# Expert stage of a decoder layer: token rows loaded as 32 by 32 squares and transposed on VectorE instead of TensorE

## The chip, the cores and the metric

The kernel runs on one core of a Trainium2 chip. The metric is the device time of one execution in microseconds, median of the runs. A profiled execution gives the trace. The engines are PE (TensorE), DVE (VectorE), ACT (ScalarE), POOL (GpSimd) and SP (SyncE, which here only issues DMAs); the name with a q behind it (SPq) is the engine's queue, in which register instructions and DMA issues are listed.

## What is computed

A decoder layer in float32 on 128 sequences of 64 tokens with 128 features: self-attention with a convolution over heads, cross-attention, and a layer of 8 experts of which each token uses two. The changed stage is the last of these. Cut to it, the reference is:

```
scores = x @ gate_w.T
mult1, mult2, idx = _sparse_mixer_top2(scores, JITTER_EPS)
out = jnp.zeros_like(x)
for e in range(E):
    w_tok = mult1 * (idx[:, 0] == e) + mult2 * (idx[:, 1] == e)
    h = jax.nn.silu(x @ w1[e].T) * (x @ w3[e].T)
    out = out + w_tok[:, None] * (h @ w2[e].T)
x = _layernorm(x + out, axis=-1)
```

x has 8192 rows of 128 features, w1 and w3 are 512 by 128 for each expert, w2 is 128 by 512.

## The kernel before, in words

Five functions run one after the other: `prepare`, `self_attention`, `cross_attention`, `experts` and `combine`. Each opens a block in which every engine has its own program, and the engines meet only through semaphores.

`cross_attention` ends by writing each token's row twice to a DRAM table `rows`, once for each expert that it chose, in a region per expert. A row of the table has 130 floats: 128 features, the token's weight for that expert (its gate), and the number of the row of `results` to which the product goes. Its last act is the making of two lists on the chip: `tile_row` (at which row of the table each tile of 128 rows starts) and `tile_weights` (which expert's weights it uses). There are 135 tiles (NT).

`experts` works through these 135 tiles. Its loop (`skewed`, line 39) runs a body for step i on every engine; `stage(i, lag, NT)` gives the tile which a part of the body works on, i minus its lag. Loading and transposing have lag 0, the hidden products lag 2 (HID), the output product lag 3 (OUT). The first 16 steps are unrolled, then a loop runs bodies of eight steps (one for each of the 8 slots of the row buffers), then the rest is unrolled: 112 tiles are loaded inside the loop and 23 outside. In a step:

- SP (line 1366) reads the tile's start from `tile_row` into a register, waits until the slot's row buffer is free (semaphore `y_sb`, seven tiles back), and issues one DMA of 128 rows by 130 floats into `f_row` (line 1370).
- PE (lines 1397 to 1435) runs four products of w1 with the transposed tile `f_xT` (line 1408), four of w3 (line 1413), then the transpose of the tile just loaded, as a product with the identity (line 1400), then four products of the hidden values with w2 (line 1422).
- ACT copies w2 of the tile's expert (line 1447), applies silu to the first products (line 1452), and copies the transposed tile from PSUM to `f_xT` (line 1442).
- DVE multiplies silu with the second products (line 1477), copies w1 and w3 of the tile's expert (line 1470), takes the row numbers out of `f_row` (line 1482), and scales the output by the gate (line 1484).
- POOL sends the 128 scaled rows to `results` with an indirect DMA (line 1384).

Each engine takes its instructions in the order in which they are written. `combine` then loads `results` (line 1533) once all of them are there.

Of the kernel before, what the change touches and what calls it, by code (L numbers as in the profile page):

```python
# [11 lines left out]
ALU = mybir.AluOpType  # L12
# [4 lines left out]
B, S, D = 128, 64, 128  # L17
H, DH, KS = 16, 8, 3
E, F = 8, 512
TOP = 2  # L20
WT = 128
ROWS = B * S + WT
NT = TOP * B * S // WT + E - 1
RW = D + 2
P = 128
# [7 lines left out]
def need(engine, semaphore, value):  # L33

    if not (isinstance(value, int) and value <= 0):
        engine.wait_ge(semaphore, value)  # L36
# [21 lines left out]
def stage(i, lag, units):  # L58

    u = i - lag  # L60
    if isinstance(i, int) and not 0 <= u < units:
        return None
    return u
# [1265 lines left out]
def experts(nc, ps, consts, rows, results, w_all, tile_row, tile_weights):  # L1329

    FC = F // P
    SLOTS = 8
    HID, OUT = 2, 3
    with ExitStack() as ctx:
        def tile(name, shape, dt=F32):
            return ctx.enter_context(nc.sbuf_tensor("f_" + name, shape, dt))

        def sem(name):
            return ctx.enter_context(nc.semaphore("f_" + name))

        row = [tile(f"row{s}", [P, RW]) for s in range(SLOTS)]
        place = [tile(f"place{s}", [P, 1], U32) for s in range(SLOTS)]
        y = [tile(f"y{s}", [P, D]) for s in range(SLOTS)]
        w13 = [tile(f"w13_{p}", [P, 2, F]) for p in range(2)]
        w2 = [tile(f"w2_{p}", [P, F]) for p in range(2)]
        xT = [tile(f"xT{p}", [P, P]) for p in range(2)]
# [2 lines left out]
        nought, gate = tile("nought", [P, 1]), tile("gate", [P, 1])  # L1349
        landed = [sem(f"landed{s}") for s in range(SLOTS)]  # L1350
        scattered = [sem(f"scattered{s}") for s in range(SLOTS)]
        x_mm, xT_sb, w13_copied, w2_copied = sem("x_mm"), sem("xT_sb"), sem("w13_copied"), sem("w2_copied")
        h1_mm, h3_mm, silu_done, hidden_done = (sem(n) for n in ("h1_mm", "h3_mm", "silu", "hidden"))
        y_mm, y_sb, opened = sem("y_mm"), sem("y_sb"), sem("opened")
        ps_1 = [ps[:, n, :] for n in range(2)]
        ps_3 = [ps[:, 2 + n, :] for n in range(2)]
        ps_y = [ps[:, 4 + n, 0:D] for n in range(2)]
        ps_x = [ps[:, 6 + n, 0:P] for n in range(2)]
        block = ctx.enter_context(nc.Block())

        def run(engine, body):
            skewed(engine, NT, OUT, 2 * SLOTS, body, turn=SLOTS)

        @block.sync
        def _(sp):
            def body(i, s):
                if (t := stage(i, 0, NT)) is not None:
                    at = sp.value_load(tile_row[0:1, bass.ds(t, 1)], min_val=0, max_val=E * ROWS)
                    need(sp, y_sb, t - SLOTS + 1)
                    sp.dma_start(row[s][:], rows[bass.ds(at, WT), :]).then_inc(landed[s], 16)  # L1370

            run(sp, body)

# [20 lines left out]

        @block.tensor
        def _(pe):
            def x_transpose(t, s):
                pe.wait_ge(landed[s], 2 * (t - s) + 16)
                need(pe, xT_sb, t - 1)
                nc.tensor.transpose(ps_x[s % 2], row[s][:, 0:D], consts["ident"][:]).then_inc(x_mm, 1)  # L1400

            def hidden_products(j, p):
                pe.wait_ge(xT_sb, j + 1)
                pe.wait_ge(w13_copied, j + 1)
                need(pe, silu_done, j - 1)
                for f in range(FC):
                    cols = slice(f * P, (f + 1) * P)
                    last = nc.tensor.matmul(ps_1[p][:, cols], w13[p][:, 0, cols], xT[p][:], start=True, stop=True)  # L1408
                last.then_inc(h1_mm, 1)
                need(pe, hidden_done, j - 1)  # L1410
                for f in range(FC):
                    cols = slice(f * P, (f + 1) * P)
                    last = nc.tensor.matmul(ps_3[p][:, cols], w13[p][:, 1, cols], xT[p][:], start=True, stop=True)  # L1413
                last.then_inc(h3_mm, 1)

            def output_products(k, p):
                pe.wait_ge(hidden_done, k + 1)
                pe.wait_ge(w2_copied, k + 1)
                need(pe, y_sb, k - 1)
                for f in range(FC):  # L1420
                    cols = slice(f * P, (f + 1) * P)
                    last = nc.tensor.matmul(ps_y[p], hidden[p][:, cols], w2[p][:, cols],  # L1422
                                            start=(f == 0), stop=(f == FC - 1))
                last.then_inc(y_mm, 1)

            def body(i, s):
                t, j, k = stage(i, 0, NT), stage(i, HID, NT), stage(i, OUT, NT)
                if j is not None:
                    hidden_products(j, s % 2)
                if t is not None:  # L1430
                    x_transpose(t, s)
                if k is not None:
                    output_products(k, (s + 1) % 2)

            run(pe, body)

        @block.scalar
        def _(act):
            def copy_xT(t, p):
                act.wait_ge(x_mm, t + 1)  # L1440
                need(act, h3_mm, t - 1)
                nc.scalar.copy(xT[p][:], ps_x[p]).then_inc(xT_sb, 1)

            def fetch_w2(j, p):
                at = act.value_load(tile_weights[0:1, bass.ds(j, 1)], min_val=0, max_val=(E - 1) * 3 * F)
                need(act, y_mm, j - 1)
                nc.scalar.copy(w2[p][:], w_all[:, bass.ds(at + 2 * F, F)]).then_inc(w2_copied, 1)  # L1447

            def silu_of(j, p):
                act.wait_ge(h1_mm, j + 1)  # L1450
                need(act, hidden_done, j - 1)
                nc.scalar.activation(silu[p][:], ps_1[p], ACT.Silu).then_inc(silu_done, 1)  # L1452

            def body(i, s):
                t, j = stage(i, 0, NT), stage(i, HID, NT)
                if j is not None:
                    fetch_w2(j, s % 2)
                    silu_of(j, s % 2)
                if t is not None:
                    copy_xT(t, s % 2)  # L1460

            run(act, body)

        @block.vector
        def _(dve):
            def fetch_w13(t, p):

                at = dve.value_load(tile_weights[0:1, bass.ds(t, 1)], min_val=0, max_val=(E - 1) * 3 * F)
                need(dve, h3_mm, t - 1)
                nc.vector.tensor_copy(w13[p][:].rearrange("p m f -> p (m f)"),  # L1470
                                      w_all[:, bass.ds(at, 2 * F)]).then_inc(w13_copied, 1)

            def multiply(j, p):
                dve.wait_ge(silu_done, j + 1)
                dve.wait_ge(h3_mm, j + 1)
                need(dve, y_mm, j - 1)
                nc.vector.tensor_tensor(hidden[p][:], ps_3[p], silu[p][:], ALU.mult).then_inc(hidden_done, 1)  # L1477

            def scale(k, s):

                need(dve, scattered[s], 2 * (k - s))
                nc.vector.tensor_copy(place[s][:], row[s][:, D + 1:D + 2])
                dve.wait_ge(y_mm, k + 1)
                nc.vector.tensor_scalar(y[s][:], ps_y[s % 2], row[s][:, D:D + 1], None, ALU.mult).then_inc(y_sb, 1)  # L1484

            def body(i, s):
                t, j, k = stage(i, 0, NT), stage(i, HID, NT), stage(i, OUT, NT)
                if j is not None:
                    multiply(j, s % 2)
                if t is not None:  # L1490
                    fetch_w13(t, s % 2)
                if k is not None:
                    scale(k, (s - OUT) % SLOTS)

            run(dve, body)


# [164 lines left out]
```

## Time and profile before

| | us |
|---|---|
| median of 3 runs (1210.39 to 1213.65) | 1210.86 |
| the profiled execution's own time | 1213.57 |
| its span, from the first to the last instruction | 1211.8 |

| engine | busy, us | share of the span | instructions |
|---|---|---|---|
| PE | 1041.6 | 86% | 9255 |
| PEld | 774.0 | 64% | 9255 |
| DVE | 844.0 | 70% | 2225 |
| ACT | 718.7 | 59% | 1335 |
| POOL | 583.6 | 48% | 801 |

PEld is TensorE's loading of weights, which overlaps its products. Register instructions, waits and the issuing of DMAs are not counted as busy, so SP has no row in the second table: what it does is seen only in the list of its queue's instructions. The time beside the span (1213.57 against 1211.8) is the start and end of the execution. The expert stage runs from about 768 us to about 1153 us of the span. A row of a view gives the line, the engine, the operation, and `out<-in` by the program's names.

### The profile page before, as it was taken

How to read it: one execution, taken by the hardware profiler on the slowest of the kernel's cores; microseconds unless marked ns; L12 is line 12 of the kernel's file. 1: busy time of each engine (PE TensorE's matmuls, PEld its weight loads, DVE VectorE, ACT ScalarE, POOL GpSimd, SP SyncE). 2: the span in 40 equal slices, each digit the busy share in tenths (PEclk: the TensorE clock that was granted, in tenths of full speed). 3: DMA queues.
4: the chain of work that ended last, by engine and by line, in shares of the span. 5: the costliest groups of instructions: out<-in, count | busy, mean ns of one | idle time of the engine just before them, and what ended most of it. 6: DMA issues, size and time to landing. Idle time of an engine off the chain costs nothing. (4 is left out here: it accounts for less than half of the span.)

```text
span 1211.8 us, 29519 instructions
## 1 busy us (share of the span) xinstructions
PE 1041.6 (86%) x9255; PEld 774.0 (64%) x9255; DVE 844.0 (70%) x2225; ACT 718.7 (59%) x1335; POOL 583.6 (48%) x801
## 2 busy tenths in 40 slices
PE   2699999999999999676776751599999999999977
PEld 1355555555555555445554530599999999999923
DVE  1789899989999999327666666266666666666548
ACT  1688888888888888355654541355555555555400
POOL 1555555555555554103776677344444444444424
PEclk9899999999999999787777765699999999999979
DMA  3101010101010100021211112111111111111167
GB/s 73 36 10 37 10 36 9 35 9 35 9 35 9 35 0 1 2 61 36 67 62 59 36 46 63 44 50 47 48 46 46 47 47 46 45 48 46 36 191 225
DMA packets 76950, 55.09 MB, mean 45 GB/s; under 512 B 11206, under 2 KB 71760, under 8 KB 76896
## 3 DMA queue, kind: packets, MB, share of 16 engines
q1 hardware_dynamic: 56704, 33.13, 9.9%
q0 software_dynamic: 8416, 16.93, 4.2%
q10 hardware_dynamic: 11776, 4.36, 1.3%
q8 instruction: 27, 0.44, 0.2%
q14 instruction: 27, 0.22, 0.1%
HBM read 32.68 MB, written 22.16 MB: 45 GB/s over the span
## 5 line engine op out<-in xcount | busy, mean ns | idle before, releaser
L539 DVE SCALAR_TENSOR_TENSOR near<-ps,c_cw,near 128x512 f32<-128x512 f32 x256 | 177.2, 742 | 28.8 <-ACT near L445 28.8
L1477 DVE TENSOR_TENSOR f_hidden<-ps,f_silu 128x512 f32<-128x512 f32 x135 | 93.4, 692 | 131.5 <-ACT f_silu L1452 113.5
L1384 POOL DMA_INDIRECT results<-f_y,f_place x135 | 134.8, 998 | 33.8 <-POOL f_gate L1382 20.0
L305 PE MATMUL ps<-near,qT 128*64 128x512 f32 x512 | 138.0, 617 | 10.0 <-DVE near L547 10.0
L907 POOL DMA_INDIRECT rows<-row,to x128 | 125.5, 980 | 43.1 <-issue 42.8
L1408 PE MATMUL ps<-f_xT,f_w 128*128 128x128 f32 x1080 | 144.4, 277 | 0.0
L1413 PE MATMUL ps<-f_xT,f_w 128*128 128x128 f32 x1080 | 143.8, 276 | 0.0
L1422 PE MATMUL ps<-f_w,f_hidden 128*128 128x128 f32 x1080 | 142.7, 275 | 0.0
L1447 ACT COPY f_w<-w_all 128x512 f32 x135 | 83.6, 619 | 97.1 <-PE ps L1422 95.3
L199 POOL TENSOR_TENSOR near<-kpad,c_cw 128x1024 f32<-128x1024 f32 x64 | 121.7, 1923 | 35.7 <-ACT kpad L426 35.7
L1408 PEld LDWEIGHTS ps<-f_xT,f_w 128*128 128x128 f32 x1080 | 133.1, 194 | 0.0
L1413 PEld LDWEIGHTS ps<-f_xT,f_w 128*128 128x128 f32 x1080 | 132.6, 193 | 0.0
L1422 PEld LDWEIGHTS ps<-f_w,f_hidden 128*128 128x128 f32 x1080 | 131.2, 192 | 0.1
L1382 POOL TENSOR_TENSOR f_gate<-f_nought 1x1 f32<-1x1 f32 x135 | 24.7, 183 | 192.6 <-DVE f_y L1484 192.5
L1470 DVE COPY f_w<-w_all 128x1024 f32 x135 | 94.1, 697 | 32.1 <-issue 29.2
L305 PE MATMUL ps<-far,qT 128*64 128x384 f32 x512 | 105.1, 489 | 0.0
L445 ACT ACTIVATE near<-kpad,c_cwb,c_cw 128x512 f32<-128x512 f32 x128 | 97.4, 809 | 2.3
L1452 ACT ACTIVATE f_silu<-ps 128x512 f32<-128x512 f32 x135 | 80.6, 597 | 24.9 <-PE ps L1408 23.1
L463 ACT COPY probsT<-ps 128x512 f32<-128x512 f32 x128 | 74.3, 581 | 34.1 <-PE ps L317 34.0
L458 ACT ACTIVATE probs<-probs 128x1024 f32<-128x1024 f32 x64 | 67.4, 1053 | 33.6 <-DVE probs L561 32.8
L555 DVE TENSOR_REDUCE top<-ps 128x16 f32<-128x1024 f32 x64 | 77.6, 1213 | 13.8 <-PE ps L305 13.8
L328 PEld LDWEIGHTS ps<-vbd,probsT 128*64 128x64 f32 x2048 | 71.8, 140 | 22.9 <-issue 20.1
(203 smaller groups left out, 1920.8 us busy)
## 6 DMA issues: line engine op xcount, KB each, us to landing
f_row<-rows SPq DMA_DIRECT2D x135, 65.0 KB, 1.8
c_parts<-results SPq DMA_DIRECT2D x16, 512.0 KB, 4.7
staged<-in_L_ffn_w SPq DMA_DIRECT2D x24, 256.0 KB, 4.1
x_in<-in_x SPq DMA_DIRECT2D x16, 256.0 KB, 2.9
ctx_in<-in_ctx SPq DMA_DIRECT2D x16, 256.0 KB, 2.9
out<-c_done ACTq DMA_DIRECT2D x16, 256.0 KB, 4.1
results<-f_y,f_place POOLq DMA_INDIRECT x135, 2.3
rows<-row,to POOLq DMA_INDIRECT x128, 2.3
```

The costliest lines, as they stand in the source:

```text
L199: return nc.gpsimd.tensor_tensor(to[half][:, :, j:j + 2, :], kpad[p][:, :, t:t + S].unsqueeze(2).to_broadcast([P, NB, 2, S]), consts["cw"] ...
L305: last = nc.tensor.matmul(ps_s[s][64 * b:64 * b + 64, 0:columns], qT[p][:, (BT * s + b) * S:(BT * s + b + 1) * S], keys[half][:, BT * s + ...
L445: nc.scalar.activation(near[half][:, :, j, :], kpad[p][:, :, 0:S], ACT.Identity, bias=consts["cwb"][:, o:o + 1], scale=consts["cw"][:, o, ...
L539: nc.vector.scalar_tensor_tensor(out=near[half][:, :, j, :], in0=ps_k, scalar=consts["cw"][:, o, 1:2], in1=near[half][:, :, j, :], op0=ALU ...
L907: pool.indirect_dma_start(rows, bass.IndirectOffsetOnAxis(to[p][:, t, n:n + 1], 0), row[p][:, t, n, :], None).then_inc(scattered[p], 16)
L1384: pool.indirect_dma_start(results, bass.IndirectOffsetOnAxis(place[s][:, 0:1], 0), y[s][:], None, bounds_check=last_place, oob_is_err=Fals ...
L1408: last = nc.tensor.matmul(ps_1[p][:, cols], w13[p][:, 0, cols], xT[p][:], start=True, stop=True)
L1413: last = nc.tensor.matmul(ps_3[p][:, cols], w13[p][:, 1, cols], xT[p][:], start=True, stop=True)
L1422: last = nc.tensor.matmul(ps_y[p], hidden[p][:, cols], w2[p][:, cols], start=(f == 0), stop=(f == FC - 1))
L1447: nc.scalar.copy(w2[p][:], w_all[:, bass.ds(at + 2 * F, F)]).then_inc(w2_copied, 1)
L1470: nc.vector.tensor_copy(w13[p][:].rearrange("p m f -> p (m f)"), w_all[:, bass.ds(at, 2 * F)]).then_inc(w13_copied, 1)
L1477: nc.vector.tensor_tensor(hidden[p][:], ps_3[p], silu[p][:], ALU.mult).then_inc(hidden_done, 1)
```

## The change

A tile's 128 by 128 features are no longer loaded with one DMA. Four DMAs bring 32 columns each: DMA j takes columns 32j to 32j+31 of all 128 rows and puts them on partitions 32j to 32j+31, in runs of 32 floats (128 bytes), so that each 32 by 32 square stands where the transposed tile has it, but is not itself transposed. A fifth DMA brings the last two columns, gate and row number, into `f_row`, which shrinks to two floats. DVE then transposes all 16 squares with one instruction into `f_xT`. The transpose on PE, the copy on ACT, the PSUM buffers `ps_x` and the semaphore `x_mm` are gone. SP waits for `xT_sb` in addition to `y_sb` before it loads into a slot again.

```
-        row = [tile(f"row{s}", [P, RW]) for s in range(SLOTS)]
+        squares = [tile(f"squares{s}", [P, P // SQ, SQ]) for s in range(SLOTS)]
+        row = [tile(f"row{s}", [P, TOP]) for s in range(SLOTS)]
...
                     at = sp.value_load(tile_row[0:1, bass.ds(t, 1)], min_val=0, max_val=E * ROWS)
                     need(sp, y_sb, t - SLOTS + 1)
-                    sp.dma_start(row[s][:], rows[bass.ds(at, WT), :]).then_inc(landed[s], 16)
+                    need(sp, xT_sb, t - SLOTS + 1)
+                    part = rows[bass.ds(at, WT), :].rearrange("(i r) c -> r i c", r=SQ)
+                    for j in range(D // SQ):
+                        sp.dma_start(squares[s][SQ * j:SQ * j + SQ, :, :],
+                                     part[:, :, SQ * j:SQ * j + SQ]).then_inc(landed[s], 16)
+                    sp.dma_start(row[s][:], rows[bass.ds(at, WT), D:D + TOP]).then_inc(landed[s], 16)
...
-            def x_transpose(t, s):
-                pe.wait_ge(landed[s], 2 * (t - s) + 16)
-                need(pe, xT_sb, t - 1)
-                nc.tensor.transpose(ps_x[s % 2], row[s][:, 0:D], consts["ident"][:]).then_inc(x_mm, 1)
...
-            def copy_xT(t, p):
-                act.wait_ge(x_mm, t + 1)
-                need(act, h3_mm, t - 1)
-                nc.scalar.copy(xT[p][:], ps_x[p]).then_inc(xT_sb, 1)
...
+            def turn(t, s):
+                dve.wait_ge(landed[s], 10 * (t - s) + 80)
+                need(dve, h3_mm, t - 1)
+                nc.vector.transpose(xT[s % 2][:], squares[s][:].rearrange("p i c -> p (i c)")).then_inc(xT_sb, 1)
...
-                nc.vector.tensor_copy(place[s][:], row[s][:, D + 1:D + 2])
+                nc.vector.tensor_copy(place[s][:], row[s][:, 1:2])
...
                     fetch_w13(t, s % 2)
+                    turn(t, s)
```

In the program's order of instructions the change shows at three places. The names are the tiles' with `f_` ahead; ISA stands for register instructions, and what an instruction waits for stands in brackets.

On SP, inside the loop, this is what one tile issues before (its start is read by TENSOR_LOAD):

```order
L1368 ISA
L1368 TENSOR_LOAD tile_row
L1368 ISA x2
L36 REGISTER_ALU
L1370 ISA [waits f_y_sb]
L1370 DMA f_row<-rows 128x130
```

And this is the same stretch now, from the wait on:

```order
L36 REGISTER_ALU
L1376 ISA [waits f_xT_sb,f_y_sb]
L1376 DMA f_squares<-rows 32x4x32
L1376 ISA
L1376 DMA f_squares<-rows 32x4x32
L1376 ISA
L1376 DMA f_squares<-rows 32x4x32
L1376 ISA
L1376 DMA f_squares<-rows 32x4x32
L1378 ISA
L1378 DMA f_row<-rows 128x2
```

One pair of register instruction and DMA has become five, each DMA with a register instruction of its own ahead of it.

On DVE, one step of the loop before:

```order
L1477 TENSOR_TENSOR f_hidden<-ps,f_silu 128x512 [waits f_y_mm,f_h3_mm,f_silu]
L1468 TENSOR_LOAD tile_weights
L1468 ISA x2
L1470 ISA [waits f_h3_mm]
L1470 COPY f_w_0<-w_all 128x1024
L1482 CAST f_place<-f_row 128x1
L1484 TENSOR_SCALAR f_y<-ps,f_row 128x128 [waits f_y_mm]
```

And the same step now:

```order
L1475 TENSOR_TENSOR f_hidden<-ps,f_silu 128x512 [waits f_y_mm,f_h3_mm,f_silu]
L1461 TENSOR_LOAD tile_weights
L1461 ISA x2
L1463 ISA [waits f_h3_mm]
L1463 COPY f_w_0<-w_all 128x1024
L1469 STREAM_TRANSPOSE f_xT<-f_squares 128x128 [waits f_h3_mm,f_landed6]
L1480 CAST f_place<-f_row 128x1
L1482 TENSOR_SCALAR f_y<-ps,f_row 128x128 [waits f_y_mm]
```

The wait for the tile's DMAs (`f_landed6`) has moved from PE to DVE, where the scaling of an older tile and the next multiplication stand behind it.

## Rows read from the trace of the kernel before

**Rows 1.** Windows view, expert stage; columns: length, busy us of each engine, granted clock, DMA.
```profile
core 0: us, PE busy (x) PEld busy (x) DVE busy (x) ACT busy (x) POOL busy (x), PEclk, DMA share, GB/s
900.00:1000.00 100.00, 100.00 (x899) 100.00 (x898) 61.04 (x143) 53.04 (x108) 42.51 (x72) 1.00 0.17 47
```

**Rows 2.** Timeline of one tile; columns: start us, length us, engine, line, operation.
```profile
781.73 0.97 PEld L1408 LDWEIGHTS ps<-f_xT,f_w 128*128 128x128 f32 x8
...
782.62 0.97 PEld L1413 LDWEIGHTS ps<-f_xT,f_w 128*128 128x128 f32 x8
...
783.51 0.14 PEld L1400 LDWEIGHTS ps<-c_ident,f_row 128*128 128x128 f32 x1
783.62 0.97 PEld L1422 LDWEIGHTS ps<-f_w,f_hidden 128*128 128x128 f32 x8
...
783.88 0.69 DVE L1477 TENSOR_TENSOR f_hidden<-ps,f_silu 128x512 f32<-128x512 f32 x1 [1.02 <-ACT f_silu L1452]
...
784.51 0.97 PEld L1408 LDWEIGHTS ps<-f_xT,f_w 128*128 128x128 f32 x8
```

**Rows 3.** Lines 1370 and 1368, SP's queue; durations in ns, least, median, most.
```profile
L1370 SPq FUSED_REGOPS  x135: 37/37/42, 768.1 to 1131.5; - x135
L1370 SPq MOVE f_row<-rows x135: 29/29/29, 768.2 to 1131.6; - x135
L1370 SPq DMA_DIRECT2D f_row<-rows x135: 332/333/368, 768.3 to 1131.7; - x135
DMA to landing us min/median/max: 1.7/1.8/3.2
L1368 SPq FUSED_REGOPS  x233: 51/152/158, 767.9 to 1129.6; - x117
L1368 SPq TENSOR_LOAD <-tile_row x135: 263/268/286, 767.6 to 1129.3; - x135
```

**Rows 4.** Timeline of SP at the stage's start, where it waits for nothing.
```profile
768.28 0.37 SPq L1370 DMA_DIRECT2D f_row<-rows  x1
769.40 0.35 SPq L1370 DMA_DIRECT2D f_row<-rows  x1
```

**Rows 5.** Waits of SP between 800 and 1140 us: total us, times, longest.
```profile
SPq L1370 <- DVE f_y L1484: 185.0, 119, 1.9
```

**Rows 6.** Lines 1370 and 1368 between 900.0 and 901.5 us, in the loop.
```profile
L1370 SPq FUSED_REGOPS  x1: 37/37/37, 900.1 to 900.1; - x1
L1368 SPq FUSED_REGOPS  x2: 51/102/152, 900.6 to 901.0; - x2
```

**Rows 7.** DMA issues elsewhere: timeline of line 173, then lines 683 and 168.
```profile
108.45 0.46 SPq L173 DMA_DIRECT2D staged<-in_L_ffn_w  x1
109.00 0.45 SPq L173 DMA_DIRECT2D staged<-in_L_ffn_w  x1
L683 ACTq DMA_DIRECT2D c_cw<-in_L_attn_conv_w x16: 288/345/592, 4.6 to 10.8; - x16
L168 SPq DMA_DIRECT2D x_in<-in_x x16: 367/378/502, 16.4 to 393.6; - x16
```

**Rows 8.** Line 726, a copy of 128 by 128 from SBUF to SBUF on DVE.
```profile
L726 DVE COPY bv_wide<-biases_v x1: 228/228/228, 12.6 to 12.6; 128x128 f32<-128x128 f32 x1
```

**Rows 9.** DMA queues: packets, MB, share of 16 engines; 5 to 10 us, then 800 to 1140.
```profile
q10 hardware_dynamic: 2188, 0.04, 25.2%
q1 hardware_dynamic: 17280, 7.99, 10.1%
```

**Rows 10.** Windows view in the cross-attention stage; columns as in rows 1.
```profile
620.00:622.00 2.00, 1.51 (x25) 1.17 (x17) 1.38 (x6) 1.19 (x3) 1.65 (x2) 1.00 0.20 67
700.00:708.00 8.00, 3.34 (x48) 2.41 (x47) 6.46 (x38) 1.83 (x5) 5.86 (x8) 0.86 0.13 43
```

**Rows 11.** Timeline of the stage's end and the next stage's start.
```profile
1147.00 0.97 PEld L1408 LDWEIGHTS ps<-f_xT,f_w 128*128 128x128 f32 x8
...
1152.51 1.00 POOL L1384 DMA_INDIRECT results<-f_y,f_place  x1 [0.16 <-issue]
1158.03 8.15 SPq L1533 DMA_DIRECT2D c_parts<-results  x5
```

More of the change, by code:

```diff
@@ L1333, in experts @@
     HID, OUT = 2, 3
+    SQ = 32
     with ExitStack() as ctx:
@@ L1351, in experts @@
         scattered = [sem(f"scattered{s}") for s in range(SLOTS)]
-        x_mm, xT_sb, w13_copied, w2_copied = sem("x_mm"), sem("xT_sb"), sem("w13_copied"), sem("w2_copied")
+        xT_sb, w13_copied, w2_copied = sem("xT_sb"), sem("w13_copied"), sem("w2_copied")
         h1_mm, h3_mm, silu_done, hidden_done = (sem(n) for n in ("h1_mm", "h3_mm", "silu", "hidden"))
@@ L1357, in experts @@
         ps_y = [ps[:, 4 + n, 0:D] for n in range(2)]
-        ps_x = [ps[:, 6 + n, 0:P] for n in range(2)]
         block = ctx.enter_context(nc.Block())
@@ L1426, in body @@
             def body(i, s):
-                t, j, k = stage(i, 0, NT), stage(i, HID, NT), stage(i, OUT, NT)
+                j, k = stage(i, HID, NT), stage(i, OUT, NT)
                 if j is not None:
                     hidden_products(j, s % 2)
-                if t is not None:
-                    x_transpose(t, s)
                 if k is not None:
@@ L1454, in body @@
             def body(i, s):
-                t, j = stage(i, 0, NT), stage(i, HID, NT)
-                if j is not None:
+                if (j := stage(i, HID, NT)) is not None:
                     fetch_w2(j, s % 2)
                     silu_of(j, s % 2)
-                if t is not None:
-                    copy_xT(t, s % 2)
             run(act, body)
@@ L1481, in scale @@
                 need(dve, scattered[s], 2 * (k - s))
-                nc.vector.tensor_copy(place[s][:], row[s][:, D + 1:D + 2])
+                nc.vector.tensor_copy(place[s][:], row[s][:, 1:2])
                 dve.wait_ge(y_mm, k + 1)
-                nc.vector.tensor_scalar(y[s][:], ps_y[s % 2], row[s][:, D:D + 1], None, ALU.mult).then_inc(y_sb, 1)
+                nc.vector.tensor_scalar(y[s][:], ps_y[s % 2], row[s][:, 0:1], None, ALU.mult).then_inc(y_sb, 1)
             def body(i, s):
```

## The prediction

> **What bounds the kernel now.** I read the windows view first. In the expert stage PE is busy for 100.00 of 100 us, at a granted clock of 1.00, which is the 2.4 GHz level [rows 1]; DVE is busy 61% and ACT 53% of the time. So PE alone sets the pace. The timeline of one tile shows how [rows 2]: the first group of weight loads starts at 781.73 us and that of the next tile at 784.51, 2.79 us later (2.78 by this row, 2.788 over several tiles), without a gap. Between lines 1413 and 1422 the transpose holds PE from 783.51 to 783.62, which is 0.11 us.
>
> The engine that the busy table does not list is SP. Its waits show that it stood 185.0 us in 119 waits for a free row buffer, in a stretch of 340 us with 120 loads [rows 5]. That is 1.54 us in each tile, so SP's own work for a tile is 2.79 - 1.54 = 1.25 us. At the start of the stage, where it waits for nothing, two loads start 1.12 us apart [rows 4]; in the loop a register instruction for the next tile and one for the wait's value come on top. Of these, the issue of the DMA takes 0.333 us, reading the tile's start 0.268, and a register instruction after it 0.152 [rows 3]. None of it counts as busy, but SP can do one such thing at a time.
>
> **What the change takes away.** On PE, 135 transposes of 0.11 us: 15 us, all of it on the path that sets the end, and the period becomes 2.68 us, if all else keeps up. On ACT, 135 copies; ACT is idle 47% of the time, and that brings nothing by itself.
>
> **What it adds on DVE.** One 128 by 128 transpose for each tile. The trace has none. The nearest row is a copy of the same size from SBUF to SBUF, 0.228 us [rows 8]; the far bound is the 128 by 512 product, 0.69 us [rows 2], and I take 0.25 to 0.35 since the shape is the copy's. DVE has one idle stretch of 1.02 us in each tile, ahead of line 1477 [rows 2], and even 0.69 fits in it. It costs nothing while that cover is there. What is new is that DVE now waits for the DMAs in the middle of its row of instructions: when a tile is late, the scaling of the tile three before and the next multiplication stand behind it.
>
> **What it adds on SP.** This term decides. Four more DMAs for each tile, each with its own register instruction and its own MOVE of the address. What one more costs can be read: between the register instruction ahead of a DMA and the first instruction after it lie 900.1 to 900.6, 0.5 us [rows 6]. Built up: 0.037 for the register instruction, 0.029 for MOVE, 0.333 for the issue [rows 3], and three hand-overs between instructions. A hand-over is 0.03 to 0.04: between two issues of line 173 lie 109.00 - 108.45 - 0.46 = 0.09 us [rows 7], with one MOVE of 0.029 in them. The sum is 0.50, or 0.53 if I split what is left of the 1.12 us of rows 4 over six instructions. I take **0.52 us**.
>
> SP's work then is 1.25 + 4 x 0.52 = **3.33 us for a tile** in the loop, and 1.12 + 2.08 = 3.20 outside it. PE needs 2.68. SP's 1.54 us of spare time do not hold 2.08. So SP becomes the engine that sets the pace, PE and DVE wait for each tile's landing, and the 15 us gained on PE turn into idle time. The 8 row buffers do not help, as they only let SP be ahead, and it no longer is. The new wait for `xT_sb` seven tiles back costs nothing for the same reason.
>
> **The bounds of that price.** The issue of a DMA of three dimensions and 128 runs of 128 bytes stands nowhere in this trace. The nearest is line 683, with 16 DMAs of 128 runs of 12 bytes in a row, 0.288 us at the least and 0.345 in the median; line 168, with 512 runs, takes 0.378, and an issue right behind another one 0.45 to 0.46 [rows 7]. With the 0.187 us of register instructions and hand-overs, one more DMA costs 0.475 to 0.637. Below that lies only the case that the register work hides altogether: the 16 issues of line 683 start (10.8 - 4.6) / 15 = 0.41 us apart, with no register work between them. I keep 0.333, as the loads here are 128 runs each too and follow each other more slowly than that.
>
> **The sum.** SP reads the first tile's start at 767.6 us, as before. 23 tiles of 3.20 and 112 of 3.33 make 73.6 + 373.0 = 446.6 us, so the last DMA of the last tile starts at about 767.6 + 446.6 - 0.4 = 1213.8 us; before, the last load started at 1131.7 [rows 3]. It lands 1.8 us later [rows 3], is transposed (0.35 with the wait), and then the stage runs out as it does now: from the last tile's first product at 1147.00 to the first load of the next stage at 1158.03 are 11.0 us [rows 11]. That gives 1213.8 + 1.8 + 0.35 + 11.0 = 1227.0 us for that load, **69 us later** than now. Nothing after it changes. Against the profiled execution's own 1213.57 us this is 1282.5 us; that execution is 2.7 us above the median of the runs, so the forecast is **1280 us**, 5.7% slower.
>
> With 0.475 for a DMA each tile is 0.18 us shorter, 24 us in all: 1256. With 0.637 it is 0.47 us longer, 63 us in all: 1343. With 0.41 it would be 59 us less: 1220, still slower than now.
>
> **The rivals.**
>
> *The loads stay hidden, and PE's 0.11 us are won (4 in 100).* The mechanism is SP's lead: it holds if SP's work stays under 2.68 us, that is, if one more DMA costs under (2.68 - 1.25) / 4 = 0.36 us. Then the time falls by 15 us, less 2 us for the first tile's later landing (four issues of 0.52), to 1198. For it speaks that the bytes are the same and that a load lands in 1.8 us, while buffers cover several tiles. Against it speaks that no two DMAs of one queue start under 0.41 us apart in these rows. The Trainium skill, "DMA: Bandwidth & Descriptors", section "Issuing engines are not separate DMA queues", says that the time that a sequencer takes to start a DMA is usually small beside the DMA itself, and by that rule this rival would win. For one load the trace agrees (0.333 against 1.8 us [rows 3]); but landings overlap and issues do not, and I hold five issues against PE's 2.68 us.
>
> *TensorE's clock falls (5 in 100).* With 3.33 us for a tile, PE is busy 80% and idle 0.66 us in each tile. In cross-attention the clock of some stretches is below 1: 0.86 with PE busy 42% [rows 10]. If the mean over the stage were 0.75, PE would need 2.68 / 0.75 = 3.57 us, 0.24 more than SP, and the time would be 32 us longer: 1312. It decides from a mean of 2.68 / 3.33 = 0.80 down. Against it: with PE busy 1.51 of 2 us the clock stood at 1.00 [rows 10].
>
> *The DMA engines become the bound (3 in 100).* A tile now makes 4 x 128 runs of 128 bytes and 128 of 8 bytes; with the 16 further packets that each DMA has now (17280 packets for 120 loads are 144 each [rows 9]) that is 720 packets. Runs of 12 bytes took 25.2% x 16 x 5 us / 2188 = 9 ns each, those of 520 bytes 10.1% x 16 x 340 us / 17280 = 32 ns [rows 9]. At 32 ns the 720 take 23 us of the 53 us that 16 engines have in 3.33 us. It would need 74 ns for a packet; at 95 ns the tile takes 4.3 us and the time is near 1410.
>
> **How the numbers follow.** The case that SP's issuing sets the pace has 88 in 100. Its own range is that of the price of a DMA; most of it lies between 1256 and 1343, and the ends are less likely than the middle, since the 0.45 us of rows 7 belong to transfers issued right behind one another, with no such register work as here between them. I let the range reach a little below 1256 towards the 0.41 us of line 683, and stop a little short of 1343: 1245 to 1335. It takes in the rival of the clock, and leaves out the rival on the fast side, that of the DMA engines, and the ends of the main case, some 15 in 100. A measurement of this kernel tells 0.3% (3.6 us) from no change. Faster by more than that needs the first rival: 0.04. Within it: 0.01, if one more DMA cost just under 0.4 us. Slower: 0.95.
>
> **What would show it.** In the profile of the changed kernel, SP's queue shows five issues some 0.52 us apart for each tile, tiles 3.3 us apart, and next to no wait for `f_y`. DVE's transpose waits for the DMAs in nearly every tile, about 1 us. PE is busy about 80% of the stage, waits at line 1411, and its clock stays at 1.00. The next stage's first load starts near 1227 us. I am wrong if SP still waits for `f_y` while PE is full (the first rival), if PE is full at a lower clock (the second), or if the DMA share nears 1 and landings take many us (the third).

## The result: 1291.66 us, slower by 6.6%

The changed kernel takes 1291.66 us (median of 4 runs, 1290.11 to 1292.56), the kernel before beside it 1212.26 us (4 runs, 1210.39 to 1214.13). The ratio is 1.0659, with a 95% interval of 1.0643 to 1.0675. The forecast was 1280 us, in a range of 1245 to 1335. The profiled execution took 1290.11 us, with a span of 1288.3 us.

I read the changed kernel's profile in the order in which the forecast names its signs. The windows view of the expert stage comes first, with columns as in [rows 1]:

```profile
core 0: us, PE busy (x) PEld busy (x) DVE busy (x) ACT busy (x) POOL busy (x), PEclk, DMA share, GB/s
1000.00:1100.00 100.00, 87.26 (x716) 81.75 (x714) 54.56 (x147) 35.84 (x59) 37.37 (x60) 1.00 0.22 38
```

PE, which was busy for 100.00 of 100 us [rows 1], now loads weights for 81.75 us; 714 loads are 29.75 tiles of 24, where there were 898, some 36 tiles of 25. Its products show as busy for 87.26, but their ends are modelled, so I go by the loads. No other engine of this table is near full. The granted clock stayed at 1.00, the 2.4 GHz level, and the DMA engines are busy 22%.

What is full is SP, which the table does not hold. This is its queue's timeline in the loop; a row of four issues runs from the first one's start to the last one's end:

```profile
836.72 1.81 SPq L1376 DMA_DIRECT2D f_squares<-rows  x4
838.71 0.35 SPq L1378 DMA_DIRECT2D f_row<-rows  x1
840.02 1.81 SPq L1376 DMA_DIRECT2D f_squares<-rows  x4
842.01 0.35 SPq L1378 DMA_DIRECT2D f_row<-rows  x1
843.26 1.81 SPq L1376 DMA_DIRECT2D f_squares<-rows  x4
845.26 0.35 SPq L1378 DMA_DIRECT2D f_row<-rows  x1
847.03 1.83 SPq L1376 DMA_DIRECT2D f_squares<-rows  x4
...
874.16 1.82 SPq L1376 DMA_DIRECT2D f_squares<-rows  x4
```

A tile follows the last one after 3.30 us (836.72 to 840.02), where [rows 2] had 2.79. The first square's issue and that of `f_row` lie 838.71 - 836.72 = 1.99 us apart, four issues, so one DMA costs 0.50 us. Once in eight tiles the step is longer: 843.26 to 847.03 is 3.77 us. There the loop turns: its own register instructions and branch (line 46) stand on SP's queue from 845.7 to 846.1. The whole round of eight is 874.16 - 847.03 = 27.13 us, or 3.39 for a tile.

The instructions behind it, by line, durations in ns, least, median, most:

```profile
L1376 SPq FUSED_REGOPS  x540: 37/37/43, 764.7 to 1219.8; - x180
L1376 SPq MOVE f_squares<-rows x540: 29/29/38, 764.7 to 1219.8; - x180
L1376 SPq DMA_DIRECT2D f_squares<-rows x540: 316/317/1760, 764.8 to 1219.9; - x180
L1378 SPq DMA_DIRECT2D f_row<-rows x135: 351/352/1027, 766.9 to 1220.4; - x135
L1371 SPq TENSOR_LOAD <-tile_row x135: 263/268/392, 764.1 to 1217.6; - x135
```

The register instruction and MOVE stand ahead of each of the 540 issues, as the order of the program had it. The wait of SP for a free buffer, 185.0 us before [rows 5], has no row left between 800 and 1200 us. In its place stand waits for SP, in the waits views of DVE and PEld between 800 and 1200 us (total us, times, longest):

```profile
DVE f_xT L1469 <- DMA f_row<-rows: 180.0, 118, 2.4
PEld ps L1411 <- DVE f_xT L1469: 66.6, 102, 1.5
```

The wait is put down to the DMA that comes last of the five, `f_row`. It is DVE that waits for it, in each of 118 tiles, 1.53 us on average, and PE waits for DVE. The transpose itself and the load queue, in the same stretch:

```profile
L1469 DVE STREAM_TRANSPOSE f_xT<-f_squares x118: 311/311/313, 801.9 to 1199.0; 128x128 f32<-128x128 f32 x118
q1 hardware_dynamic: 84806, 7.87, 16.9%
```

84806 packets for 118 tiles are 719 each, and 16.9% x 16 x 400 us / 84806 is 12.8 ns for one.

The stage's end, in the timeline:

```profile
1222.22 0.31 DVE L1469 STREAM_TRANSPOSE f_xT<-f_squares 128x128 f32<-128x128 f32 x1 [1.43 <-DMA f_row<-rows]
...
1222.58 0.97 PEld L1411 LDWEIGHTS ps<-f_xT,f_w 128*128 128x128 f32 x8 [0.47 <-DVE f_xT L1469]
...
1233.62 2.24 SPq L1532 DMA_DIRECT2D c_parts<-results  x4
```

The last `f_row` issue starts at 1220.4, the transpose 1.8 us after it, the products 0.36 us later, and from there 11.04 us pass to the next stage's first load. That load came at 1158.03 [rows 11] and now comes at 1233.62, **75.6 us later**, which is nearly all of the 76.5 us between the two profiled executions (1290.11 against 1213.57).

### The profile page after: what moved, and what is told of

It is laid out like the page before. It is cut to its first block and busy times, and to the rows that moved or that the text cites. A ratio compares the mean times of both kernels' runs of the same rounds, so it can differ in the third digit from the quotient of the medians.

```text
span 1288.3 us, 30835 instructions
## 1 busy us (share of the span) xinstructions
PE 1057.6 (82%) x9120; PEld 767.3 (60%) x9120; DVE 861.6 (67%) x2360; ACT 682.4 (53%) x1200; POOL 596.0 (46%) x801
## 5 line engine op out<-in xcount | busy, mean ns | idle before, releaser
L1411 PE MATMUL ps<-f_xT,f_w 128*128 128x128 f32 x1080 | 157.0, 289 | 87.5 <-DVE f_xT L1469 86.7
L1469 DVE STREAM_TRANSPOSE f_xT<-f_squares 128x128 f32<-128x128 f32 x135 | 42.0, 311 | 207.1 <-DMA f_row<-rows 207.1
L1392 POOL DMA_INDIRECT results<-f_y,f_place x135 | 146.7, 1087 | 33.4 <-POOL f_gate L1390 20.0
L1416 PE MATMUL ps<-f_xT,f_w 128*128 128x128 f32 x1080 | 143.5, 276 | 0.0
L451 ACT ACTIVATE far<-kpad,c_cw 128x512 f32<-128x512 f32 x128 | 85.7, 725 | 0.0
```

The lines of the kernel that those rows point to most:

```text
L451: last = nc.scalar.activation(far[half][:, :, o, :], kpad[p][:, :, 2:S + 2], ACT.Copy, scale=consts["cw"][:, HH * half + o, 2:3])
L1392: pool.indirect_dma_start(results, bass.IndirectOffsetOnAxis(place[s][:, 0:1], 0), y[s][:], None, bounds_check=last_place, oob_is_err=Fals ...
```

## The experiments

Theory A is that of the forecast: what SP issues sets the pace, as soon as it needs more than TensorE. Rival B has the DMA engines, or the landing of short runs, in its place; rival C has VectorE's transpose and its wait in the middle of VectorE's row. The runs are compared with the kernel before on the same chip: 1210.96 us (7 runs) for the first four, 1211.3 us (9 runs) for the others. It took 1212.26 beside the changed kernel, so by the kernel before, times here and 1291.66 compare to within some 1.3 us. A time without an interval is a single run. The gains of e2, e3, e5 and e6 are 0.6 to 1.2%; each interval leaves out 1.

**e1: five DMAs, TensorE's transpose.** The kernel before with the load alone changed: nothing on DVE or ACT, and on PE only the count that it waits for.

```
-                    sp.dma_start(row[s][:], rows[bass.ds(at, WT), :]).then_inc(landed[s], 16)
+                    for j in range(4):
+                        sp.dma_start(row[s][:, 32 * j:32 * j + 32],
+                                     rows[bass.ds(at, WT), 32 * j:32 * j + 32]).then_inc(landed[s], 16)
+                    sp.dma_start(row[s][:, D:], rows[bass.ds(at, WT), D:]).then_inc(landed[s], 16)
...
-                pe.wait_ge(landed[s], 2 * (t - s) + 16)
+                pe.wait_ge(landed[s], 10 * (t - s) + 80)
```

> The kernel before, with TensorE's transpose and ScalarE's copy, but each tile's rows loaded by five DMAs on SP (four of 128 rows by 32 columns, one of the last two columns). Theory A (SP's issuing of DMAs sets the pace): SP needs about 3.31 us for a tile as in the changed kernel, PE 2.79 us, so the time stays where the changed kernel's is, 1285 to 1297 us, with no wait of SP for a free buffer. Rival B (the DMA engines or the landing of runs of 128 bytes set the pace): also about 1291 us. Rival C (VectorE's transpose and its wait in the middle of VectorE's row of instructions set the pace): back to about 1212 us, since nothing is added on VectorE.

Measured: 1296.06 us. Its rows, first the issues by line, then PEld's waits between 800 and 1100 us:

```profile
L1371 SPq DMA_DIRECT2D f_row<-rows x540: 332/333/1429, 768.9 to 1223.5; - x180
```

```profile
PEld ps L1403 <- DMA f_row<-rows: 48.1, 88, 1.6
```

SP has no row of waits. The whole loss is there without any transpose on VectorE, and the transpose on TensorE, which is back, waits for the DMA itself. Rival C falls as the cause of the loss. Rival B is not touched by this run, as the runs are of 128 bytes here too.

**e2: one DMA, VectorE's transpose.** The reverse: the DMA of before, and the rest of the changed kernel. The squares then stand in other places than they should, so this is not the layer's result.

```
...
-                    for j in range(D // SQ):
-                        sp.dma_start(squares[s][SQ * j:SQ * j + SQ, :, :],
...
+                    sp.dma_start(row[s][:], rows[bass.ds(at, WT), :]).then_inc(landed[s], 16)
...
-                nc.vector.transpose(xT[s % 2][:], squares[s][:].rearrange("p i c -> p (i c)")).then_inc(xT_sb, 1)
+                nc.vector.transpose(xT[s % 2][:], row[s][:, 0:D]).then_inc(xT_sb, 1)
...
```

> The changed kernel, but with the one DMA of 128 rows by 130 columns of before, and VectorE's transpose reading the rows as they lie. Each 32 by 32 square then stands in another place of the transposed tile than it should, so the products are of a rearranged tile; all instructions but the loads are those of the changed kernel. Theory A: SP's work for a tile is 1.25 us again, TensorE sets the pace at 2.68 us, so the 15 us of the transposes are won: 1195 to 1200 us, and SP waits again for a free buffer, about 1.4 us a tile. Rival B: the same, 1195 to 1200 us. Rival C: clearly above 1212 us, up to 1290 us, since VectorE's instructions and their order are those of the changed kernel.

Measured: 1196.3 us (1195.27 to 1197.05), ratio 0.988, interval 0.9863 to 0.9896. Windows view, then SP's waits between 800 and 1100 us:

```profile
900.00:1100.00 200.00, 200.00 (x1793) 200.00 (x1793) 143.14 (x372) 90.39 (x150) 88.81 (x150) 1.00 0.17 48
```

```profile
SPq L1373 <- DVE f_y L1477: 154.6, 112, 1.6
```

PE is full again, SP waits 1.38 us a tile for buffers, and the time is 14.7 us under the kernel before. So the 15 us of the transposes are real, and DVE's 0.31 us costs nothing while the load is early. Only the loads stand between this and 1291.66, and rival C falls here too.

**e3: five DMAs from fixed places.** Same shapes, bytes and packets; no tile start is read on SP and no address computed. The tiles' own rows are left out.

```
-                    at = sp.value_load(tile_row[0:1, bass.ds(t, 1)], min_val=0, max_val=E * ROWS)
...
-                    part = rows[bass.ds(at, WT), :].rearrange("(i r) c -> r i c", r=SQ)
+                    first = E * ROWS if isinstance(t, int) and t >= TOP * T else s * ROWS
+                    part = rows[first:first + WT, :].rearrange("(i r) c -> r i c", r=SQ)
...
```

> The changed kernel with the same five DMAs for a tile, of the same shapes and bytes, but each slot always loads from the same place, which is written into the program: SP reads no tile start and computes no address. The tiles' own rows are left out of the computation, and the places that the results are sent to come from a table of row numbers. Theory A: SP's work falls to five issues of about 0.36 us and a wait, 1.8 to 2.0 us, under TensorE's 2.68 us, so 1195 to 1202 us, TensorE busy all the time, SP waiting for free buffers. Rival B: as the packets are the same, it stays at 1285 to 1295 us. Rival C: it stays there too.

Measured: 1197.68 us (1197.11 to 1200.69), ratio 0.9896, interval 0.9878 to 0.9913. The timeline of SP for one tile and the next, then its waits between 800 and 1100 us, the issues by line, and the load queue between 800 and 1140 us:

```profile
899.96 1.74 SPq L1376 DMA_DIRECT2D f_squares<-rows  x4
901.74 0.44 SPq L1378 DMA_DIRECT2D f_row<-rows  x1
902.34 1.74 SPq L1376 DMA_DIRECT2D f_squares<-rows  x4
```

```profile
SPq L1376 <- DVE f_y L1484: 20.8, 69, 0.6
```

```profile
L1376 SPq DMA_DIRECT2D f_squares<-rows x540: 311/432/1917, 767.1 to 1118.3; - x180
```

```profile
q1 hardware_dynamic: 88026, 8.16, 19.8%
```

The same packets now flow at TensorE's pace (19.8% of the engines' time against 16.9%), so rival B falls. But the number behind my 1.8 to 2.0 us was off: I took 0.36 us for an issue, and the four of a tile take 901.74 - 899.96 = 1.78 us, 0.445 each on average. By line in narrow stretches, the first of the four and the other three:

```profile
L1376 SPq DMA_DIRECT2D f_squares<-rows x1: 313/313/313, 900.0 to 900.0; - x1
L1376 SPq DMA_DIRECT2D f_squares<-rows x3: 432/432/432, 900.3 to 901.3; - x3
```

The first stands behind a wait and a register instruction and takes 0.31 us, as an issue does in the changed kernel (0.32); one that follows at once takes 0.43, of the same shape and with the same fixed address. SP's work is 902.34 - 899.96 = 2.38 us for a tile, it waits little, and fits under 2.68 by less than I had thought. Against the 3.30 us of the changed kernel that saves 0.92: from the `f_row` issue to the next tile's first square, where the tile's start is read, 1.31 us (838.71 to 840.02) have become 0.60, and the four squares have gone from 1.99 to 1.78. So most of what e3 saves is the reading of the tile's start; the register work ahead of each DMA is for the greater part made up for by a shorter issue.

**e4: one of the five on ScalarE's queue.** Nothing is left out.

```
...
+            def load_square(t, s):
+                at = act.value_load(tile_row[0:1, bass.ds(t, 1)], min_val=0, max_val=E * ROWS)
+                need(act, xT_sb, t - SLOTS + 1)
+                part = rows[bass.ds(at, WT), :].rearrange("(i r) c -> r i c", r=SQ)
+                act.dma_start(squares[s][P - SQ:, :, :], part[:, :, D - SQ:D]).then_inc(landed[s], 16)
...
```

> The changed kernel with the fourth square's DMA issued by ScalarE's queue, behind its silu; ScalarE reads the tile's start for itself. Bytes, packets and VectorE's work are unchanged. Theory A: SP's work for a tile falls by one DMA, 0.50 us, to 2.81 us (2.87 with the turn of the loop every eight tiles), so the time falls by some 68 us to about 1224 us; if ScalarE's own row (0.62 + 0.60 us of work, two reads of registers of about 0.6 us, and the issue of 0.4 us: 2.8 us) does not keep up it may be up to 1245 us. Rivals B and C: no change, 1285 to 1295 us.

Measured: 1222.4 us, 69 us under the changed kernel, 0.51 us for each of 135 tiles. SP's timeline, the fifth issue of two tiles in a row:

```profile
911.74 0.35 SPq L1378 DMA_DIRECT2D f_row<-rows  x1
...
914.56 0.35 SPq L1378 DMA_DIRECT2D f_row<-rows  x1
```

They lie 2.82 us apart, as most do; over the loop's 112 tiles, with its turns, the mean is 2.89 (813.00 to 1136.44). ACT keeps up. Waits of DVE and of ACT between 800 and 1100 us:

```profile
DVE f_xT L1477 <- DMA f_row<-rows: 101.0, 102, 2.0
ACT f_w L1449 <- PE ps L1425: 127.4, 94, 1.7
```

The DMA that DVE waits for is still SP's last one, not the square from ACT's queue, and ACT itself waits for PE. SP has no row of waits: it still sets the pace.

**e5: every second tile by squares.** Odd tiles are loaded and transposed as in the changed kernel, even tiles as before.

```
...
+                    if s % 2 == 0:
+                        sp.dma_start(row[s][:], rows[bass.ds(at, WT), :]).then_inc(landed[s], 16)
+                        return
...
+                    if s % 2:
+                        turn(t, s)
...
```

> Every second tile is loaded and transposed as in the changed kernel (five DMAs, VectorE), the others as in the kernel before (one DMA, TensorE). Theory A (SP's issuing of DMAs sets the pace where it needs more than TensorE): SP needs (1.25 + 3.31) / 2 = 2.28 us for a tile, 2.34 with the turn of the loop, TensorE 2.68 + 0.11 / 2 = 2.73, so TensorE sets the pace and 67 transposes of 0.11 us are won: 7.5 us less than before, some 1204 us, with SP waiting for free buffers. Rival B (the DMA engines): also hidden, about 1204 us. Rival C (VectorE's transpose and its wait): between 1205 and 1250 us.

Measured: 1204.56 us (1203.8 to 1204.82), ratio 0.9943, interval 0.9929 to 0.9956: faster than both kernels, and 0.6% under the one before. Windows view, then SP's waits between 800 and 1100 us:

```profile
900.00:1100.00 200.00, 200.00 (x1795) 200.00 (x1794) 131.72 (x329) 98.80 (x183) 86.58 (x147) 1.00 0.22 47
```

```profile
SPq L1378 <- DVE f_y L1503: 37.7, 49, 1.0
```

**e6: two of the five on ScalarE's queue.** As e4, and the last two columns go there too.

```
...
+                need(act, y_sb, t - SLOTS + 1)
...
+                act.dma_start(row[s][:], rows[bass.ds(at, WT), D:D + TOP]).then_inc(landed[s], 16)
...
```

> The changed kernel with the fourth square's DMA and that of the last two columns issued by ScalarE's queue; SP keeps three squares. Nothing is left out. Theory A: SP's work is 3.31 - 2 x 0.50 = 2.31 us for a tile, under TensorE's 2.68; ScalarE waited 1.3 us a tile for TensorE with one such DMA at a tile of 2.87 us, so a second one of 0.5 us just fits in 2.68. TensorE sets the pace, the 15 us of the transposes are won: 1195 to 1203 us, SP waiting for free buffers; if ScalarE's row is too tight, up to 1215 us. Rival B: 1291 us, as the packets are those of the changed kernel.

Measured: **1199.43 us** (1198.69 to 1200.51), ratio 0.9903, interval 0.9888 to 0.9918. This is the best version that computes the whole layer. Windows view, SP's waits between 800 and 1100 us, and ACT's timeline of one tile:

```profile
900.00:1100.00 200.00, 200.00 (x1793) 200.00 (x1793) 142.69 (x375) 83.63 (x150) 92.81 (x148) 1.00 0.28 48
```

```profile
SPq L1376 <- DVE f_y L1491: 38.7, 75, 1.0
```

```profile
900.14 0.62 ACT L1450 COPY f_w<-w_all 128x512 f32 x1 [1.67 <-issue]
900.66 0.59 ACT L1455 ACTIVATE f_silu<-ps 128x512 f32<-128x512 f32 x1
901.12 0.33 ACTq L1444 DMA_DIRECT2D f_squares<-rows  x1
901.62 0.40 ACTq L1445 DMA_DIRECT2D f_row<-rows  x1
```

PE is full, and the change's own five DMAs and DVE transpose are all there. Moving two issues to another queue takes off 92 us. Packets, rows and results are those of the changed kernel, so rival B, which stood at 1291 us, falls here without anything left out.

**e7: a sixth DMA.** One that carries 1 KB for nobody, on SP.

```
...
+                    sp.dma_start(spare[s][:], rows[bass.ds(at, WT), D:D + TOP]).then_inc(landed[s], 16)
...
```

> The changed kernel with a sixth DMA on SP for each tile: the last two columns are loaded a second time, into a tile that nobody reads (1 KB, 128 runs of 8 bytes). Theory A: one more DMA of 0.50 to 0.54 us on SP, 135 times: 68 to 73 us more than the changed kernel, 1358 to 1366 us. Rival B: the packets grow by a fifth in number and the bytes by 1.5%: between 0 and 20 us more.

Measured: 1361.01 us, 69.4 us over the changed kernel, again 0.51 us for a tile. SP's timeline:

```profile
900.13 1.85 SPq L1377 DMA_DIRECT2D f_squares<-rows  x4
902.16 0.35 SPq L1379 DMA_DIRECT2D f_row<-rows  x1
902.61 0.38 SPq L1380 DMA_DIRECT2D f_spare<-rows  x1
904.03 1.85 SPq L1377 DMA_DIRECT2D f_squares<-rows  x4
```

This tile is 3.90 us; over the loop's 112 tiles the mean is 3.91 (831.79 to 1269.54 by the sixth issue), where the changed kernel has 3.39. A DMA of 1 KB (e7) costs here what one of 16 KB does (e4): what is paid for is its issue.

## Why the prediction was right, and where its terms were off

**What bounds it.** The step that decided was that SP, whose work no busy row counts, had 1.54 us to spare in a tile and was given 2.08. The signs named for it are there: five issues about 0.5 us apart, no wait of SP, PE no longer full, its clock at 1.00.

**The price of one more DMA.** Taken as 0.52 us; 0.50 by the timeline, 0.51 by e4 (one less) and e7 (one more). It was bounded between 0.475 and 0.637.

**What the change takes away.** The 15 us of TensorE: 14.7 us in e2, where nothing hides them. In the changed kernel they are idle time, as forecast. In e6 they come back, less about 3 us; the forecast had put 2 us to the first tile's later landing, and what keeps them in e6 was not tried.

**The transpose on DVE.** Taken as 0.25 to 0.35 us; it is 0.311. That DVE would wait about 1 us a tile was too little: it is 1.53 us. The wait for silu ahead of line 1477 [rows 2] is gone, because multiplications now come late anyway, and its time has moved to the wait for the DMA. It changes nothing in the sum.

**The sum was too short**, by 7.6 us for the profiled execution (1282.5 against 1290.11). The other 4 us between 1280 and 1291.66 lie between one execution and the median: the profiled one was 2.7 us above it before and is 1.55 under it now. The term that was mis-sized is SP's time for the whole stage. From the first reading of a tile's start (764.1) to the start of the last `f_row` issue (1220.4) pass 456.3 us; I had 446.2 (767.6 to 1213.8). The loop explains most of it. Its 112 tiles run from the `f_row` issue of the 17th tile to that of the 129th, which stand in SP's timeline as:

```profile
821.35 0.35 SPq L1378 DMA_DIRECT2D f_row<-rows  x1
...
1201.07 0.35 SPq L1378 DMA_DIRECT2D f_row<-rows  x1
```

That is 379.7 us, where I had 112 x 3.33 = 373.0, so 6.7 us. Most steps between two tiles are 3.30 to 3.32, a little under my 3.33; but I had not counted the turn, whose step is 3.69 to 3.80 once a round, and a step of 3.46 to 3.48 two tiles behind it (850.42 to 853.88), whose cause is open. In the kernel before neither showed, since SP waited anyway. The other 3.4 us lie in the 23 unrolled tiles. Most of their steps are 3.10 to 3.17, under my 3.20, but a few single issues are long (up to 1.76 us by line 1376), and in two places SP's queue stands still for some 0.35 us between two instructions; what it waits for there was not tried. Against these 10 us stands that SP began the stage 3.5 us earlier in this execution, before anything that the change touches, so the sum came closer than its main term did. The end of the stage came out as summed: landing 1.8, to the products 0.36 where I had 0.35 from landing, then 11.04 for 11.0.

**The rivals.** That the loads stay hidden did not happen, and its condition was the right one to watch: e5 and e6, which bring SP's work under TensorE's, both gain. The clock did not fall, at PE's weight loads busy 81.75 of 100 us. The DMA engines had room at 22%, and a packet took 12.8 ns, between the 9 and the 32 of the forecast; e3 and e6 show the same packets at TensorE's pace. The forecast's floor for one DMA, 0.41 us, was a mean that a few long issues of line 683 (up to 0.592) had lifted: in the timeline of the kernel before two of them start at 9.72 and 10.10, 0.38 us apart. SP's work would then be 1.25 + 4 x 0.38 = 2.77 us, still over 2.68. The rule of the Trainium skill that was weighed ("DMA: Bandwidth & Descriptors", section "Issuing engines are not separate DMA queues") says that starting a DMA from another engine only saves the sequencer's time, which is usually small beside the DMA. The trace agrees for one DMA: 0.32 us of issue against 1.8 us to landing. But landings overlap and issues do not: five DMAs of 16 KB and less, 0.50 us each, and the reading of the start did not fit into 2.68 us, and what the second queue saved was 92 us in e6.

## What to carry to other kernels

Before a load is cut into several DMAs, the issuing queue's own time for a tile must be counted from the trace (reading of addresses, register work, issue, the turn of the loop) and held against the tile's period; the queue's wait for free buffers shows what it has to spare, and here a DMA cost 0.5 us whatever it carried. A queue that is too full can be relieved by another engine's queue, if that engine has the time in its own row: in e4 ACT still waited for PE, 1.36 us in each of 94 waits, and in e6 it took a second DMA. A change that wins on the engine that sets the pace is worth only what the next one leaves, and the next one may be an engine that the busy table does not list.

## What was not expected of the hardware

The same issue, of the same shape and with a fixed address, takes 0.43 us when it follows another at once and 0.31 behind a wait and a register instruction (both in e3); in the changed kernel, with some 0.18 us of register work and hand-overs ahead of it, it takes 0.32. Two that follow at once start 0.47 us apart (0.43 and 0.04 between them), two with register work 0.50. So addresses from registers cost only some 0.03 us for a DMA here. Why an issue that follows at once is the longer one was not tried; on ACT's queue the issues of line 683, of another shape, follow at once and take 0.345 us [rows 7]. The turn of SP's loop costs 0.4 to 0.5 us, by its steps of 3.69 to 3.80 beside 3.30 to 3.32. VectorE's transpose of 128 by 128 float32 takes 0.311 us; the Trainium skill, "VectorE: DVE Perf Modes", section "The three transpose paths", gives 311 ns for bf16, and here twice the bytes take the same time.
